# Loop weights loaded during the node stage, and the first edge rows fetched at its end

### Which function is being tuned?

```python
xn = layernorm(layernorm(x), ln1)
q, k, v = xn @ Wq + bq, xn @ Wk + bk, xn @ Wv + bv          # 8 heads of 32
ep = edge_attr @ We + be                                    # 106250 x 32, shared by the heads
score = (q[dst] * (k[src] + ep)).sum(-1) * 32**-0.5 * edge_weight
a = segment_softmax(score, dst)
h = layernorm(x) + alpha * (segment_sum(a * v[src], dst) @ Wo + bo)
h = h + beta * (gelu(layernorm(h, ln2) @ W1 + b1) @ W2 + b2)
x = x + h
out = x + layernorm(x) @ WfT + bf
```

### Which lines change?

The memory of the loop's weights is taken before the node stage, and SyncE issues their loads in that stage ahead of the stores of tile 34. The edge rows of window 0 get a tile of their own, fetched as GpSimd's last instruction of the node stage. At the start of the window stage GpSimd issues the gathers of the first chunk before the first node and edge fetches, and TensorE, ScalarE and VectorE do the preparations with the weights ahead of most of window 0's work. Two buffers of the node stage share memory, to make room.

```diff
-        blk = [sb(f"blk{i}", [P, BATCH, BLK], I32) for i in range(DBB)]
+        shared = sb("shared", [P, max(DBB * BATCH * BLK, NW * META * NW)])
+        blk = [shared[:, i * BATCH * BLK:(i + 1) * BATCH * BLK].bitcast(I32).rearrange("p (i n) -> p i n", i=BATCH)
+               for i in range(DBB)]
-        meta = sb("meta", [P, NW, META, NW])
+        meta = shared[:, 0:NW * META * NW].rearrange("p (j m w) -> p j m w", j=NW, m=META)
...
-        ADDS, EVACS = 22, 18
+        ADDS, EVACS, LATER = 22, 18, 34
...
+            def load_later():
+                we3, part = keep["we3"], TURN - ROW
+                sp.wait_ge(we_zero, 1)
+                sp.dma_start(we3[0:ED, 0, 0:DH], t["We"]).then_inc(keep["we_in"], 16)
...
+                for name, dst in (("W1", "w1"), ("Wo", "wo"), ("W2", "w2"), ("WfT", "wf")):
+                    sp.dma_start(keep[dst][:], t[name].rearrange("(c p) n -> p c n", p=P)).then_inc(keep["w_in"], 16)
...
             for w in range(NW):
+                if w == LATER:
+                    load_later()
                 kv_copied(sp, w)
...
# node stage, end of GpSimd's program
+            pool.wait_ge(table_done, 6)
+            pool.indirect_dma_start(keep["edge"][:].rearrange("p c n -> p (c n)"), None, t["edges"][:, :],
+                                    bass.IndirectOffsetOnAxis(ap=keep["ptr"][:, 0:1].bitcast(U32), axis=0)
+                                    ).then_inc(keep["edge_in"], 16)
# window stage, SyncE
-            sp.wait_ge(we_zero, 1)
-            sp.dma_start(we3[0:ED, 0, 0:DH], t["We"]).then_inc(we_in, 16)
...
-            for name, dst in (("Wo", wo), ("W2", w2), ("WfT", wf)):
-                sp.dma_start(dst[:], t[name].rearrange("(c p) n -> p c n", p=P)).then_inc(w_in, 16)
             sp.wait_ge(w_in, 10 * 16)
# window stage, GpSimd
-                if v >= EDB:
+                if v > EDB:
...
-            edges(0)
+            nc.gpsimd.iota(slot_i[:], [[1, MAXC]], base=0, channel_multiplier=0).then_inc(slot_made, 1)
+            gather(0)
             nodes(0)
             edges(1)
             nodes(1)
-            nc.gpsimd.iota(slot_i[:], [[1, MAXC]], base=0, channel_multiplier=0).then_inc(slot_made, 1)
             known, stored = 2, 0
-            for g in range(G):
+            for g in range(1, G):
# window stage, TensorE
             pe.wait_ge(we_in, 64)
-            for g in ahead(-1):
-                turn(g)
-                spread(g)
+            turn(0)
+            spread(0)
             pe.wait_ge(w_in, 10 * 16)
...
             m.then_inc(wf_sum, 1)
+            for g in ahead(-1)[1:]:
+                turn(g)
+                spread(g)
# window stage, ScalarE
-            query(0)
             act.wait_ge(slot_done, 1)
             masks(0)
-            for g in ahead(-1):
+            efT_copy(0)
+            act.wait_ge(b1_ps, 1)
+            efT_copy(1)
+            for c in range(KC):
+                nc.scalar.activation(w1[:, c], w1[:, c], ACT.Identity, scale=lng[:, c:c + 1]).then_inc(wprep, 1)
+            query(0)
+            for g in ahead(-1)[2:]:
                 efT_copy(g)
             masks(1)
-            act.wait_ge(b1_ps, 1)
-            for c in range(KC):
-                nc.scalar.activation(w1[:, c], w1[:, c], ACT.Identity, scale=lng[:, c:c + 1]).then_inc(wprep, 1)
# window stage, VectorE
-            for g in range(FIRST[1]):
-                chunk(g)
             dve.wait_ge(w_in, 10 * 16)
...
             nc.vector.tensor_tensor(b1[:], b1[:], p_h[0][:, 0:FC], ALU.add).then_inc(wprep, 1)
+            for g in range(FIRST[1]):
+                chunk(g)
```

More of the change, by code:

```diff
@@ L185, in node_stage @@
         nt_out = [sem(f"nt_out{i}") for i in range(NTB)]
+        we_zero = sem("we_zero")
         iota_done, tri_done, half_done, ident_done = sem("iota_done"), sem("tri_done"), sem("half_done"), sem("ident_done")
@@ L267, in _ @@
             load_x(2)
+            def load_later():
+                we3, part = keep["we3"], TURN - ROW
+                sp.wait_ge(we_zero, 1)
+                sp.dma_start(we3[0:ED, 0, 0:DH], t["We"]).then_inc(keep["we_in"], 16)
+                sp.dma_start(we3[ROW:TURN, 0, DH:2 * DH], t["We"][0:part, :]).then_inc(keep["we_in"], 16)
+                sp.dma_start(we3[0:ED - part, 1, DH:2 * DH], t["We"][part:ED, :]).then_inc(keep["we_in"], 16)
+                sp.dma_start(we3[ROW - part:ROW - part + ED, 1, 2 * DH:3 * DH], t["We"]).then_inc(keep["we_in"], 16)
+                for name, dst in (("W1", "w1"), ("Wo", "wo"), ("W2", "w2"), ("WfT", "wf")):
+                    sp.dma_start(keep[dst][:], t[name].rearrange("(c p) n -> p c n", p=P)).then_inc(keep["w_in"], 16)
+                with nc.allow_non_contiguous_dma(reason="short vectors, once"):
+                    for name, dst in (("ln2_g", "lng"), ("ln2_b", "lnb"), ("b1", "b1")):
+                        sp.dma_start(keep[dst][:], t[name].rearrange("(c p) -> p c", p=P)).then_inc(keep["w_in"], 16)
+                for n, name in enumerate(("alpha", "beta")):
+                    sp.dma_start(keep["oab"][:, n:n + 1], t[name].rearrange("(a n) -> a n", a=1).broadcast_to([P, 1])
+                                 ).then_inc(keep["w_in"], 16)
+                sp.dma_start(keep["bf"][:], t["bf"].rearrange("(a n) -> a n", a=1).broadcast_to([P, D])
+                             ).then_inc(keep["w_in"], 16)
             for w in range(NW):
+                if w == LATER:
+                    load_later()
                 kv_copied(sp, w)
@@ L662, in rounds @@
                 dve.wait_ge(over_done, 11)
+            nc.vector.memset(keep["we3"][:], 0.0).then_inc(we_zero, 1)
             nc.vector.memset(again[:], 1.0).then_inc(cont_done, 1)
@@ L748, in window_stage @@
         ring = sb("ring", [P, SLOTS, 2 * D])
-        edge = [sb(f"edge{i}", [P, max(CAP[i::EDB]), ROW]) for i in range(EDB)]
+        rows = [sb(f"edge{i}", [P, max(CAP[i + (i == 0) * EDB::EDB]), ROW]) for i in range(EDB)]
         nd = [sb(f"nd{i}", [P, 3, D]) for i in range(NDB)]
@@ L762, in window_stage @@
         we3, wo, wf, w1, w2, b1 = (keep[n] for n in ("we3", "wo", "wf", "w1", "w2", "b1"))
-        bf, ones = sb("bf", [P, D]), sb("m_ones", [P, P])
+        bf, oab, lng, lnb, w_in, we_in = (keep[n] for n in ("bf", "oab", "lng", "lnb", "w_in", "we_in"))
         lnd = sb("o_lnd", [P, KC])
-        oab = sb("oab", [P, 2])
-        lng, lnb = sb("o_lng", [P, KC]), sb("o_lnb", [P, KC])
         att = sb("att", [P, D])
@@ L790, in window_stage @@
         kv_in = keep["kv_in"]
-        we_in, w_in, we_zero, b1_ps, wprep = sem("we_in"), sem("m_w_in"), sem("we_zero"), sem("b1_ps"), sem("m_wprep")
+        b1_ps, wprep = sem("b1_ps"), sem("m_wprep")
         slot_made, slot_done, fill_done = sem("slot_made"), sem("slot_done"), sem("fill_done")
@@ L806, in window_stage, with edge, edge_landed @@
         LAST = NW + LAG
+        def edge(v):
+            return rows[v % EDB] if v else keep["edge"]
+        def edge_landed(eng, v):
+            if v:
+                eng.wait_ge(edge_in[v % EDB], 16 * (v // EDB + (v % EDB > 0)))
+            else:
+                eng.wait_ge(keep["edge_in"], 16)
         def inside(y):
@@ L862, in _ @@
         def _(sp):
-            sp.wait_ge(we_zero, 1)
-            part = TURN - ROW
-            sp.dma_start(we3[0:ED, 0, 0:DH], t["We"]).then_inc(we_in, 16)
[L866 to L876, removed]
-            for name, dst in (("Wo", wo), ("W2", w2), ("WfT", wf)):
-                sp.dma_start(dst[:], t[name].rearrange("(c p) n -> p c n", p=P)).then_inc(w_in, 16)
             sp.wait_ge(w_in, 10 * 16)
@@ L889, in edges @@
                     pool.wait_ge(ke_done, FIRST[u + 1])
-                pool.indirect_dma_start(edge[v % EDB][:, 0:CAP[v], :].rearrange("p c n -> p (c n)"), None,
+                pool.indirect_dma_start(edge(v)[:, 0:CAP[v], :].rearrange("p c n -> p (c n)"), None,
                                         t["edges"][:, :],
@@ L906, in gather @@
                 if s0 == 0:
-                    pool.wait_ge(edge_in[v % EDB], 16 * (v // EDB + 1))
+                    edge_landed(pool, v)
                 if BEFORE[g] >= 0:
@@ L912, in gather @@
                                             bass.IndirectOffsetOnAxis(
-                                                ap=edge[v % EDB][:, s0 + i, ED + 1:ROW].bitcast(U32), axis=0)
+                                                ap=edge(v)[:, s0 + i, ED + 1:ROW].bitcast(U32), axis=0)
                                             ).then_inc(kv_in[g % INFLIGHT], 16)
@@ L947, in turn @@
                 if s0 == 0:
-                    pe.wait_ge(edge_in[v % EDB], 16 * (v // EDB + 1))
+                    edge_landed(pe, v)
                 if use_edge[g]:
                     pe.wait_ge(copied, use_edge[g])
-                flat = edge[v % EDB][:, s0:s0 + k, :].rearrange("p k n -> p (k n)")
+                flat = edge(v)[:, s0:s0 + k, :].rearrange("p k n -> p (k n)")
                 for j, n in turns(k):
```

(27 more changed lines are left out.)

### What did one profiled run look like?

The page is one execution under the profiler, slowest core; times in us unless marked ns, Lnnn a source line. Parts: engine busy times, 40 slices in busy tenths (PEclk is TensorE's granted clock), DMA queues, the critical chain, the costliest instruction groups (busy, mean ns, idle before and its releaser), DMA issues. The chain is left out here.

```text
span 1593.5 us, 21686 instructions
## 1 busy us (share of the span) xinstructions
PE 1326.4 (83%) x7277; PEld 1121.5 (70%) x7277; DVE 1332.4 (84%) x1752; ACT 794.9 (50%) x1913; POOL 1098.0 (69%) x1232
## 2 busy tenths in 40 slices
PE   5777875899999999899898988898898888778794
PEld 2344644788888888788787877777787777667573
DVE  5779303999999999999999999999999999989941
ACT  8645452366655565465454545453453443333244
POOL 3886446677777777777777777777777777777500
PEclk9988995799999999999999999999999999989997
DMA  6676358677777777777777777777777777777500
GB/s 196 200 234 221 116 219 280 194 226 219 221 225 218 216 225 225 214 227 218 224 229 216 231 217 219 227 221 221 229 221 228 226 224 224 219 226 234 159 7 11
DMA packets 111115, 330.93 MB, mean 208 GB/s; under 512 B 21948, under 2 KB 31292, under 8 KB 110876
## 3 DMA queue, kind: packets, MB, share of 16 engines
q0 software_dynamic: 83744, 286.48, 59.9%
q1 hardware_dynamic: 27260, 43.05, 7.5%
HBM read 290.92 MB, written 38.54 MB: 207 GB/s over the span
## 5 line engine op out<-in xcount | busy, mean ns | idle before, releaser
L911 POOL DMA_INDIRECT ring<-kv_table,edge x863 | 819.6, 950 | 262.9 <-issue 258.9
L974 PE MATMUL m_agg<-ring,ident 128*128 128x256 f32 x1726 | 430.0, 400 | 0.0
L974 PEld LDWEIGHTS m_agg<-ring,ident 128*128 128x128 f32 x1726 | 334.7, 201 | 44.9 <-DVE ring L1294 0.3
L1232 DVE TENSOR_TENSOR ring<-ring,m_ep 128x1536 f32<-128x1536 f32 (+3 forms) x165 | 253.1, 1534 | 44.9 <-DMA ring<-kv_table,edge 41.5
L1244 DVE TENSOR_TENSOR ring<-ring,m_x 128x1536 f32<-128x1536 f32 (+3 forms) x165 | 255.5, 1548 | 10.8 <-DVE ring L1232 0.5
L1252 DVE TENSOR_REDUCE score<-ring 128x48 f32<-128x1536 f32 (+3 forms) x165 | 255.3, 1548 | 8.9
L964 PE MATMUL m_ep<-we,efT 99*128 99x96 f32 (+3 forms) x1184 | 177.0, 293 | 98.2 <-ACT efT L1102 61.4
L964 PEld LDWEIGHTS m_ep<-we,efT 99*128 99x128 f32 (+2 forms) x1184 | 160.5, 207 | 123.9 <-ACT efT L1102 79.6
L1294 DVE TENSOR_TENSOR ring<-ring,m_x 128x1536 f32<-128x1536 f32 (+3 forms) x158 | 238.2, 1540 | 5.1 <-ACT m_x L1119 5.1
L1016 PEld LDWEIGHTS m_h<-normT,w 128*128 128x128 f32 x1568 | 190.0, 192 | 6.3 <-ACT normT L1145 1.4
L1016 PE MATMUL m_h<-normT,w 128*128 128x128 f32 x1568 | 190.7, 275 | 0.9 <-ACT normT L1145 0.9
(11 more groups left out here) (176 smaller groups left out, 1712.3 us busy)
## 6 DMA issues: line engine op xcount, KB each, us to landing
node_table<-nt SPq DMA_DIRECT2D x49, 384.0 KB, 3.4
ring<-kv_table,edge POOLq DMA_INDIRECT x863, 3.7
kv_table<-kv SPq DMA_DIRECT2D x49, 256.0 KB, 2.8
x<-in_x SPq DMA_DIRECT2D x7, 896.0 KB, 6.7
w<-in_W SPq DMA_DIRECT2D x2, 1024.0 KB, 10.5
blk<-in_dst,blk_no POOLq DMA_INDIRECT x50, 3.6
edge<-in_edges,ptr_i POOLq DMA_INDIRECT x49, 5.0
nd<-node_table,nid POOLq DMA_INDIRECT x49, 5.0
```

The source lines that it names most:

```text
L911: pool.indirect_dma_start(ring[:, PLACE[g] + i, :], None, t["kv"][:, :], bass.IndirectOffsetOnAxis(ap=edge[v % EDB][:, s0 + i, ED + 1:ROW] ...
L974: m = pe.matmul(p_agg[:, 0:D], ident[:], ring[:, PLACE[g] + i, D:2 * D], start=s0 + i == 0, stop=s0 + i == CAP[v] - 1)
L1232: nc.vector.tensor_tensor(a, a, p_ep[g % 2][:, 0:k * DH].rearrange("p (k d) -> p k d", d=DH).unsqueeze(2).broadcast_to([P, k, H, DH]), ALU.add
```

### How long did it take before?

| | before |
|---|---|
| time, median of 3 runs | 1595.14 us (1591.77 to 1596.73) |
| profiled execution's own time | 1595.63 us |
| its span | 1593.5 us |
| VectorE busy | 1332.4 us (84%) |
| TensorE busy | 1326.4 us (83%) |
| GpSimd busy | 1098.0 us (69%) |
| ScalarE busy | 794.9 us (50%) |
| gathers into the ring on GpSimd | 863, 950 ns each, 0.3 us between two issues |
| last store of the node tables issued, first instruction of the window stage | 228.12 us, 231.25 us |
| last gather into the ring issued | 1499.72 us |
| DMA engines' share, 100 to 215 us and 240 to 260 us | 0.51 and above 1.0 |

### What did the forecast say?

The prediction took GpSimd's serial stream of gather issues to bound the loop: 8.5 us of wait plus 1.25 us of edge fetch saved, 2 us of stall added, 1595.1 - 9.75 + 2 = 1587.4 us, between 1583 and 1594 us.

### Faster or slower?

Run time went down by 0.8%.

| | before | after |
|---|---|---|
| time, median of 4 runs | 1594.47 us (1591.77 to 1596.73) | 1584.47 us (1583.81 to 1586.54) |
| after / before, 95% interval | | 0.992 (0.9899 to 0.994) |
| profiled execution's own time, its span | 1595.63 us, 1593.5 us | 1586.54 us, 1584.8 us |
| VectorE's first instruction of the window stage | 231.25 us | 233.42 us |
| fetch of window 4's edge rows, from there | 51.51 us | 41.91 us |

The medians differ by 10.0 us. The ratio of 0.992 is a larger step, 12.8 us of 1594.47 us, with an interval of 9.6 to 16.1 us.

A forecast was written before the change was run, and what follows sets the result against it.

The forecast's parts named there:

- GpSimd's stream bounds the loop, and its one wait is worth its length: Window loop: GpSimd's serial gather issues bind it; its 8.5 us wait at an edge fetch for VectorE's key addition disappears.
- VectorE was late because its gathers shared the DMA engines with the weights, then because of the weights, then for 4.1 us of scaling: Window stage's start: with weights in place, VectorE weighs its first chunk near 258 us, not 272.24; key addition about 271.
- One edge fetch less, 1.25 us: GpSimd's path ahead of the gathers: one edge fetch removed, 0.95 us plus 0.30 us of issue, 1.25 us saved.
- An allowance of 2 us for a stall of the node stage: Node stage: loads queue in SyncE ahead of tile 34's stores; 2 us of stall allowed, which TensorE cannot win back.
- The way to a slower kernel: Node stage: stores held 15 us, landing 15 us later; 12 us stall against 9.75 gain, 1597.4 us; slower by over 0.3%: 0.06.
- The range, 1583 to 1594 us: Whole kernel: predicted time between 1583 and 1594 us around 1587.4 us; chance 0.74 for faster by over 0.3%.

### Why was the prediction right in its mechanism and wrong in one term?

The time fell by 10.0 us between the medians (1594.47 to 1584.47 us) and by 12.8 us by the ratio of 0.992, with an interval of 9.6 to 16.1 us; 7.7 us were forecast. The main cause is that GpSimd's stream of gather issues no longer stops for 8.5 us at the fetch of window 4's edge rows. The forecast fell short because it took 2 us off the gain for a stall of the node stage that did not come.

- *GpSimd's stream bounds the loop, and its one wait is worth its length.* Right, within the noise. With a fourth edge tile put into the kernel before and nothing else, the wait went and the time fell from 1593.22 to 1586.74 us, 6.5 us (4.9 to 9.7 by the interval), though VectorE began as late as ever. With seven idle fetches put into the changed kernel at the same place, VectorE kept its early start and the time rose to 1592.19 us, 0.9992 of the kernel before. Nor was the gain taken back later: from that fetch to the last gather GpSimd took 1217.0 us before and 1217.3 us after, and 1214.3 to 1217.3 us over all seven traces. The Trainium skill, page "DMA: Bandwidth & Descriptors", section "SWDGE vs HWDGE vs iDMA", says that the descriptors of DMAs issued from GpSimd are computed in software on its own cores. The trace agrees in that a gather occupies GpSimd itself: the 863 gathers before took 0.94 to 1.09 us of it each, with 0.3 us between two.
- *VectorE was late because its gathers shared the DMA engines with the weights, then because of the weights, then for 4.1 us of scaling.* Right in the main, with one link left out. Before, the last gather of the first chunk landed 6.7 us after its issue, with the DMA engines' share at 1.04 (237 to 245 us); after, 3.7 us, with a share of 0.52 (233.5 to 241.5 us). The Trainium skill, page "DMA: Bandwidth & Descriptors", section "Issuing engines are not separate DMA queues", says that DMAs of all issuing engines end on the same 16 DMA engines and interleave. The trace agrees, by these landings. The link left out is a bias product of TensorE with W1: before, TensorE began it at 259.93 us, when the last weights had landed, and VectorE waited 7.1 us for it, against 0.3 us for the weights themselves. VectorE was forecast to weigh its first chunk near 258 us, to end the key addition that GpSimd needs at about 271, with GpSimd at the fetch at about 273. The trace has 258.38, 271.77 and 275.33, in a stage that began 2.17 us later; counted from the stage's start as before, that is 256.2, 269.6 and 273.2.
- *One edge fetch less, 1.25 us.* Right in the trace, but only because the wait is gone too. With the weights moved and this fetch put back, GpSimd came to window 4 1.28 us later; the kernel took 1584.55 us, so the time does not resolve it. With this fetch moved alone, the wait grew from 8.5 to 9.7 us and the kernel took 1593.59 us, no gain. From the stage's start to the fetch of window 4 the two traces differ by 9.60 us; 9.75 were forecast.
- *An allowance of 2 us for a stall of the node stage.* This is the step that failed: it measured 0. From tile 33's kv store to the stage's last store both kernels need 51.86 us. SyncE was held for 13.2 us instead of the 15 us taken from the old place, and the stores landed within 4.3 us of their issue: together 17.5 us, inside the 18.2 us of four store tiles at 4.56 us each. The part that did wait, GpSimd's additions with 11.5 us, had slack. The price is real where the slack is smaller: with the loads ahead of tile 40, where a tile passes every 2.8 us, ScalarE waited 4.8 us for a free tile and the kernel took 1588.59 us. The prediction had put issue time and stores close to the 18 us but not over it, so the 2 us were caution and not a stall worked out; without them the sum is a gain of 9.75 us, near the 10.0 us of the medians and at the lower edge of the interval.
- *The way to a slower kernel: stores held for 15 us that land another 15 us later behind the weights, 12 us of stall.* It did not come: the hold was 13.2 us, and no store of that stretch landed more than 4.3 us after its issue.
- *The range, 1583 to 1594 us.* It lay too high for the same reason: its middle carried the 2 us, and its upper half allowed for more stall yet. The median of 1584.47 us lies near its lower end, and the time by the ratio, 1581.7 us, below it. The traces show a cause for 9.2 to 9.6 us of gain (the last gather and the fetch of window 4, from the stage's start); whether there is more, up to the 12.8 us of the ratio, stays open, as the median of the kernel before lay between 1593.22 and 1596.21 us in three sets of runs.

The profiled executions differ by 8.7 us of span, which is no clean measure: the changed one entered the window stage 2.17 us later, and its tail after the last gather was 1.64 us shorter. The late entry was there before the first load was issued (tile 33's store came 2.19 us later). The tail ranged from 92.1 to 94.1 us over seven traces, 93.67 us with only the edge fetch put back, so it is not put down to the change.

### What carries over to other kernels?

Find the engine whose stream has no pause, and look for its few real waits in the list of waits: here a wait was worth nearly its length, early as it lay (8.5 us taken away gave 6.5 us, 8.7 us of issues put in cost 7.7 us), and work taken out of the stream ahead of a wait was worth nothing until the wait was gone. Loads of a later stage can be moved under an earlier one at no cost if the time that they hold the issuing queue, and a store's landing, are shorter than the store tiles times the pace of a tile at that place; work that out and charge the difference, not a round allowance. Two places were tried here, one on either side of that line: 17.5 against 18.2 us cost nothing, about 17 against 11.2 us cost 4.1 us. Where a tile used in turn is the cause of such a wait, a further tile made from unused room can take most of the gain without moving anything (6.5 of 10.0 us here).

### What did the runs show of the hardware that was not expected?

A small DMA can hold SyncE's queue for long: alpha's load, 0.5 KB, held it for 6.23 us in the kernel before, 4.39 us in the changed one and 3.9 to 6.7 us in the five others. It came each time right behind a bias load of 4 KB in short pieces, with 1 MB of weights or more issued just before. Beta's load, of the same size and next in the queue, took 0.44 and 0.43 us. Why it is that one was not tried.

The granted clock of TensorE in the first stage differs between executions. The windows view from 16 to 40 us, kernel before and then changed kernel; columns are the stretch, its length, busy us (and instructions) of the five engines, the granted clock, the DMA engines' share, GB/s:

```profile
16.00:40.00 24.00, 20.25 (x63) 11.22 (x64) 16.37 (x47) 23.38 (x60) 8.52 (x24) 1.00 0.54 183
```

```profile
16.00:40.00 24.00, 20.59 (x55) 11.45 (x55) 13.25 (x36) 20.81 (x54) 6.16 (x22) 0.86 0.42 143
```

A share at 1.2 GHz instead of 2.4 goes with eight matmuls fewer in the same stretch. It is not the change's doing: with the weights left in the window stage (four edge tiles, or the edge fetch alone) it was 0.86 as well. Nor does the stage's end follow it alone: the window stage began at 231.25 us with 1.00, and with 0.86 at 231.70 us in one trace and 235.73 us in another. Over seven traces the window stage began between 231.25 and 237.95 us, and up to 235.73 us without the late loads, so a single trace's span does not weigh a change of some microseconds; distances from a stage's start do.
